# Layer 0 of a four-layer model: three low-precision sweeps and four full ones in place of two and five, and the mixture's work shared anew among them

### Which function is being tuned?

```python
def step(carry, inp):                       # 512 times, one token after another
    state, y_prev = carry
    xBC_t, dt_t, z_t = inp
    xBC = silu(xBC_t + y_prev @ W_rxbc.T)
    dtr = silu(dt_t + y_prev @ W_rdt.T)
    x_t, Bv, Cv = split(xBC)
    dt = softplus(dtr + dt_bias)
    dA = exp(dt * A)
    state = state * dA + dt * x_h * B_hn
    y = (state * C_hn).sum(-1) + D_param * x_h
    g = y * silu(z_t)
    yn = g * rsqrt(mean(g * g) + EPS) * norm_w
    return (state, yn), yn @ W_out.T

# mixture: 8 experts of hidden width 512; a token uses the one with the largest affinity
h = relu(einsum('etd,efd->etf', xn, w1) + b1)
y = x + einsum('etf,edf->etd', h, w2) + b2
gated = a * y + (1 - a) * x
out = einsum('te,etd->td', onehot, gated)

x = x + recurrence(layernorm(x)) * silu(mixture(layernorm(x)))
```

### What does the change do?

- Sweep 2 becomes a low one; four full sweeps follow, and the bound `SETTLED` is doubled. The feed in three parts remains in sweep 3 alone.
- The fill is 13, 15, 16, 6, 6, 6, 6 units, with a new place, `mid`, between the second and the third product of the log decays.
- Experts are weighed at two places of a sweep: as before after the small products, and now also between the two halves of the feedback.
- Six expert inputs instead of four are made in setup, the other two in sweep 0 ahead of the exponentials; the third part of the feedback weights comes after four inputs.
- In the last sweep the last expert is weighed and the gate summed before the feedback; the output projection runs by halves into two banks.

```diff
@@ -87,10 +87,10 @@
 PRE = (B_T, C_T, X_T[0], X_T[1])
 HN = CK * NHM
 BT_COLS = (CK - 1) * P
-START_SWEEPS = 2
-SWEEPS = 5
+START_SWEEPS = 3
+SWEEPS = 4
 W_PARTS = 3
-SETTLED = 2.0 ** -13
+SETTLED = 2.0 ** -12
 
 
 
@@ -321,12 +321,13 @@
             pool.wait_ge(s["ident_loaded"], 16)
             pool.wait_ge(s["set"], 3)
             starting_weights(pool, m, start)
-            pool.wait_ge(s["r_parts"], 3)
-            pool.tensor_tensor(m["w_r"][:, 2, :, :], w_raw, m["w_r"][:, 1, :, :], ALU.subtract).then_inc(signal["rest"], 1)
             pool.wait_ge(signal["pick_spread"], 16)
-            for e in range(FT):
+            for e in range(IN_SETUP):
+                if e == FT:
+                    pool.wait_ge(s["r_parts"], 3)
+                    pool.tensor_tensor(m["w_r"][:, 2, :, :], w_raw, m["w_r"][:, 1, :, :], ALU.subtract).then_inc(signal["rest"], 1)
                 pool.wait_ge(signal["t_ready"], e + 1)
-                pool.tensor_tensor(w["xe"][:, e, :], w["xe"][:, e, :], w["h"][:, e, :], ALU.mult).then_inc(signal["xe_done"], 1)
+                pool.tensor_tensor(w["xe"][:, e, :], w["xe"][:, e, :], w["h"][:, e, :] if e < FT else w["tmp"][e % 2], ALU.mult).then_inc(signal["xe_done"], 1)
             pool.wait_ge(s["row_mm"], 2)
             pool.memset(m["E"][:, :, 0:P], 0.0)
 
@@ -446,6 +447,8 @@
             row_moved(0)
             make_mats(act, 8, True)
             make_mats(act, 9, True)
+            for e in range(FT, IN_SETUP):
+                hidden_input(act, w, e).then_inc(signal["t_ready"], 1)
             row_moved(1)
             act.wait_ge(s["r_parts"], 2)
             act.activation(m["w_r"][:, 1, :, :], w_raw, ACT.Copy).then_inc(s["r_parts"], 1)
@@ -557,15 +560,16 @@
 
 
 MIX_FIRST = 4
+IN_SETUP = FT + 2
 UPS = NE + 1
 ALL_UPS = FT * UPS
 UNITS = ALL_UPS + NE * FT
 
 
-FILL = {0: dict(cross=4, own=5, tail=6), 1: dict(fed=1, head=3, cross=3, own=4, tail=3), 2: dict(fed=1, head=3, cross=2, own=3, tail=3),
-        3: dict(fed=1, head=2, cross=1, own=2, tail=2), 4: dict(fed=1, head=2, cross=1, own=1, tail=2), 5: dict(fed=1, head=2, own=1, tail=2),
-        6: dict(head=2, cross=1, own=1, tail=2)}
-PLACES = ("fed", "head", "cross", "own", "tail")
+FILL = {0: dict(head=2, mid=2, cross=1, own=4, tail=4), 1: dict(fed=1, head=4, mid=2, cross=2, own=3, tail=3), 2: dict(fed=1, head=5, mid=2, cross=2, own=2, tail=4),
+        3: dict(fed=1, head=2, mid=1, own=1, tail=1), 4: dict(fed=1, head=2, mid=1, own=1, tail=1), 5: dict(fed=1, head=2, mid=1, own=1, tail=1),
+        6: dict(fed=1, head=2, mid=1, own=1, tail=1)}
+PLACES = ("fed", "head", "mid", "cross", "own", "tail")
 
 
 def units(k, place):
@@ -579,13 +583,21 @@
     return [n for n in range(FT) if UPS * (n + 1) - 1 in done], [e for e in range(NE) if ALL_UPS + FT * (e + 1) - 1 in done]
 
 
-def weighable(k):
-
-    return range(max(0, units(k, "head").stop - ALL_UPS) // FT) if k in FILL else range(NE)
-
-
-def newly_weighable(k):
-    return weighable(k)[len(weighable(k - 1)) if k else 0:]
+def weighable(k, place):
+
+    return min(NE, max(0, units(k, place).stop - ALL_UPS) // FT) if k in FILL else NE
+
+
+def weighed_early(k):
+    return range(weighable(k - 1, "own") if k else 0, weighable(k, "head"))
+
+
+def weighed_late(k):
+    return range(weighable(k, "head"), weighable(k, "own"))
+
+
+def summed_in(k):
+    return range(weighable(k - 1, "head") if k else 0, weighable(k, "head"))
 
 
 PER_SWEEP = dict(dt_mm=1, pre_mm=4, dt_sum=1, dt_pre=1, pre_done=4, dtr_done=1, act_done=4, g_mm=1, bT_mm=1, bT_done=1, xT_mm=1, dt_w_done=4,
@@ -597,6 +609,7 @@
 MIXED = ("up_mm", "h_done", "down_mm", "weighted", "summed")
 ENDING = ("diff", "worst_done", "worst_mm", "out_mm", "gated", "gate_done", "scaled", "flag_done", *NORM)
 NORM_BANKS = (2, 3, 4, 5)
+OUT_BANKS = (6, 7)
 
 
 def recurrence(nc, mem, sweeps, out, w=None, loaded=None, routed=None, later=()):
@@ -694,7 +707,7 @@
                 w_r, w_rdt, Yb, av, lda, lda_upto, bT, dtx, dtxe, S, GM = (m[n] for n in (
                     "w_r", "w_rdt", "Yb", "act", "lda", "lda_upto", "bT", "dtx", "dtxe", "S", "GM"))
                 fed = k or not from_zero
-                parts = 1 if is_low(k) else W_PARTS if k < START_SWEEPS + 2 else W_PARTS - 1
+                parts = 1 if is_low(k) else W_PARTS if k < START_SWEEPS + 1 else W_PARTS - 1
 
                 def turn(to, a):
 
@@ -759,6 +772,7 @@
                         last = turn(xT_bank(c)[:, j * P:(j + 1) * P], av[:, X_T[j], chunk(c)])
                 last.then_inc(s["xT_mm"], 1)
                 log_decays(1)
+                fill(k, "mid")
                 log_decays(2)
                 log_decays(3)
                 fill(k, "cross")
@@ -821,10 +835,11 @@
                 sweep(k, m)
             if True:
                 g = sweeps[LAST]["g"]
-                need(pe, "y_done", LAST, 2)
-                for h in range(2):
-                    last = pe.matmul(ps[0][:, :], out["w_out"][:, h, :], g[:, h, :], start=(h == 0), stop=(h == 1))
-                last.then_inc(s["out_mm"], 1)
+                for q, cols in enumerate(HALVES):
+                    need(pe, "y_done", LAST, q + 1)
+                    for h in range(2):
+                        last = pe.matmul(ps[OUT_BANKS[q]][:, 0:HALF], out["w_out"][:, h, :], g[:, h, cols], start=(h == 0), stop=(h == 1))
+                    last.then_inc(s["out_mm"], 1)
                 norm_on_tensor(pe, s, mem, out["x1"], NORM_BANKS, 1)
                 pe.wait_ge(s["worst_done"], 1)
                 pe.transpose(ps[1][0:1, 0:P], out["worst"][:, :], mem["ident"][:, :]).then_inc(s["worst_mm"], 1)
@@ -858,11 +873,11 @@
                     for j in range(2):
                         keep(k - 1, j)
                 if w is not None and k == 0:
-                    for e in range(FT, NE):
+                    for e in range(IN_SETUP, NE):
                         picked_input(e)
-                for e in newly_weighable(k) if w is not None else ():
+                for e in summed_in(k) if w is not None else ():
                     add_expert(e)
-            for e in newly_weighable(LAST + 1) if w is not None else ():
+            for e in summed_in(LAST + 1) if w is not None else ():
                 if e < NE - 1:
                     add_expert(e)
             for j in range(2):
@@ -907,21 +922,19 @@
                         act.activation(m["bT"][:, :, :].rearrange("p c n -> p (c n)"), ps[4][:, 0:BT_COLS], ACT.Copy).then_inc(s["bT_done"], 1)
                     need(act, "d_mm", k, c + 1)
                     act.activation(m["decay"][:, c, :, :].rearrange("p h t -> p (h t)"), ps[D_BANK[c]][:, :], ACT.Exp).then_inc(s["decay_done"], 1)
+                filled(k, "mid")
                 filled(k, "cross")
                 for q in range(2):
                     need(act, "decay_done", k, 3 + q)
                     for j in range(2):
                         last = act.activation(own_bank(q, j), av[:, X_T[j], HALVES[q]], ACT.Copy, scale=m["d_skip"][:, j:j + 1])
                     last.then_inc(s["skip_done"], 1)
+                for e in range(IN_SETUP, NE) if w is not None and k == 0 else ():
+                    act.wait_ge(routed["xe_done"], e - 1)
+                    hidden_input(act, w, e).then_inc(routed["t_ready"], 1)
                 for q in range(2):
                     need(act, "e_mm", k, q + 1)
                     act.activation(E[:, :, PAST[q]], past(q), ACT.Exp).then_inc(s["E_done"], 1)
-                if w is not None and k == 0:
-                    for e in range(FT, FT + 2):
-                        hidden_input(act, w, e).then_inc(routed["t_ready"], 1)
-                    for e in range(FT + 2, NE):
-                        act.wait_ge(routed["xe_done"], e - 1)
-                        hidden_input(act, w, e).then_inc(routed["t_ready"], 1)
                 if w is not None and k == START_SWEEPS:
                     for j in range(2):
                         act.activation(m["Y"][:, j, :], m["Yb"][:, j, 1:], ACT.Copy).then_inc(s["y_kept"], 1)
@@ -966,7 +979,7 @@
                 dtr, dt_w, dt_abs, dt, lda, dt_end, small = (m[n] for n in ("dtr", "dt_w", "dt_abs", "dt", "lda", "dt_end", "small"))
                 Gm, decay, GM, lda_upto, dtx, dtxe, S, E, g, rs = (m[n] for n in ("Gm", "decay", "GM", "lda_upto", "dtx", "dtxe", "S", "E", "g", "rs"))
                 low = is_low(k)
-                parts = W_PARTS if k < START_SWEEPS + 2 else W_PARTS - 1
+                parts = W_PARTS if k < START_SWEEPS + 1 else W_PARTS - 1
 
                 def by_chunk(a):
                     return a[:, :].rearrange("p (c h) -> p c h", c=CK)
@@ -1006,7 +1019,7 @@
                     pre_activation(3)
                 need(dve, "small_mm", k, 1)
                 dve.tensor_copy(small[:, :], small_bank).then_inc(s["small_moved"], 1)
-                for e in newly_weighable(k) if w is not None else ():
+                for e in weighed_early(k) if w is not None else ():
```

(20 more changed lines are left out.)

### Where does the old version spend its time?

One profiled execution on the slowest core, in us unless ns is written; L12 is line 12 of the kernel. 1 busy time (PEld: TensorE's weight loads), 2 busy tenths in 40 slices (PEclk: granted clock), 3 DMA queues, 4 the chain that ended last, 5 costly groups with the idle time before them and its releaser, 6 DMA issues. The chain is left out here.

```text
span 500.9 us, 8612 instructions; the slowest of 8 cores (496.5 to 500.9 us)
## 1 busy us (share of the span) xinstructions
PE 426.0 (85%) x2874; PEld 265.0 (53%) x2874; DVE 327.9 (65%) x892; ACT 311.0 (62%) x725; POOL 182.4 (36%) x196
## 2 busy tenths in 40 slices
PE   4977679899999898998837886998998877899993
PEld 3646334455676565665522544445665342577772
DVE  4795375555767776666756364568887243999984
ACT  4588744537354555537452265749998254999993
POOL 3235341103042241407039000263630014999950
PEclk9987589799999999898986597899999988999997
DMA  7691940000000000000007862275300003600000
GB/s 202 199 309 35 269 124 0 2 0 2 0 1 1 1 1 0 1 2 0 1 4 175 217 154 87 66 164 112 86 2 3 0 21 100 132 2 3 2 3 21
DMA packets 15025, 31.39 MB, mean 63 GB/s; under 512 B 4884, under 2 KB 9316, under 8 KB 14180
## 3 DMA queue, kind: packets, MB, share of 16 engines
q1 hardware_dynamic: 14980, 30.82, 23.5%
HBM read 28.84 MB, written 1.97 MB: 62 GB/s over the span
## 5 line engine op out<-in xcount | busy, mean ns | idle before, releaser
L1664 ACT ACTIVATE l_sc<-l_sc,l_nmax 128x512 f32<-128x512 f32 (+3 forms) x128 | 81.1, 638 | 6.4 <-DVE l_nmax L1729 6.1
L1729 DVE CUSTOM_DVE_ANT_0 l_sc<-bank,l_gb 128x512 f32<-128x512 f32 (+3 forms) x128 | 71.6, 584 | 7.6 <-PE bank L1606 6.9
L1613 PE MATMUL bank<-ident,l_sc 128*128 128x128 f32 x416 | 69.3, 280 | 5.5 <-ACT l_sc L1664 4.2
L1613 PEld LDWEIGHTS bank<-ident,l_sc 128*128 128x128 f32 x416 | 47.7, 140 | 26.9 <-ACT l_sc L1664 23.5
L1697 POOL TENSOR_TENSOR l_gb<-l_position_bias,l_gate 128x512 f32<-128x512 f32 x56 | 58.0, 1063 | 8.5 <-DVE l_nmax L1729 8.5
L854 POOL TENSOR_TENSOR l_lda_upto<-l_upto,l_lda 128x512 f32<-128x512 f32 x20 | 20.2, 1039 | 103.3 <-DVE l_lda L996 103.3
L1606 PE MATMUL bank<-k_stack,q_stack 96*128 96x512 bf16 (+3 forms) x128 | 42.6, 343 | 1.0 <-DMA k_stack<-l_parts_dram_k 1.0
L1593 DVE COPY l_PT<-bank 128x512 f32<-128x512 f32 (+3 forms) x64 | 37.6, 587 | 3.4 <-PE bank L1613 3.0
L676 PE MATMUL bank<-l_xe,l_position_bias 128*128 128x512 f32 x64 | 34.5, 675 | 1.2 <-POOL l_xe L836 1.2
L1591 ACT ACTIVATE l_PT<-bank 128x512 f32<-128x512 f32 (+3 forms) x64 | 32.2, 503 | 0.0
L684 PE MATMUL bank<-l_position_bias 128*128 128x512 f32 x64 | 30.9, 594 | 0.0
(11 more groups left out here) (390 smaller groups left out, 943.3 us busy)
## 6 DMA issues: line engine op xcount, KB each, us to landing
l_position_bias<-l_bias_rows_dram SPq DMA_DIRECT2D x16, 448.0 KB, 7.3
l_position_bias<-in_w SPq DMA_DIRECT2D x2, 2048.0 KB
l_xe<-moe_pick SPq DMA_DIRECT2D x1, 2048.0 KB, 8.4
l_position_bias<-moe_coef SPq DMA_DIRECT2D x1, 2048.0 KB, 8.2
l_share<-l_share_dram SPq DMA_DIRECT2D x4, 512.0 KB, 6.2
q_stack<-l_parts_dram_q SPq DMA_DIRECT2D x2, 864.0 KB
k_stack<-l_parts_dram_k SPq DMA_DIRECT2D x6, 288.0 KB
l_parts_dram_q<-l_parts SPq DMA_DIRECT2D x6, 128.0 KB, 1.7
```

The lines of the kernel that those rows point to most:

```text
L1613: last = pe.transpose(ps[TURN_BANKS[n % NTURN]][:, j * P:(j + 1) * P], sc[:, n % RING_TILES, j * P:(j + 1) * P], mem["ident"][:, :])
L1664: act.activation(sc[:, n % RING_TILES, 0:k], sc[:, n % RING_TILES, 0:k], ACT.Exp, scale=-1.0, bias=nmax[:, n:n + 1], accum_out=rsum[:, i, ...
L1729: dve.tensor_tensor_reduce(sc[:, n % RING_TILES, 0:k], mem["ps"][SCORE_BANKS[n % NBUF]][:, 0:k], b, 1.0, 3e38, ALU.add, ALU.min, nmax[:, n ...
```

### How fast was the old version?

| | |
|---|---|
| median of 3 runs | 507.03 us (504.72 to 508.51) |
| profiled execution | 502.72 us, its slowest core's span 500.9 us |
| TensorE busy, whole span | 426.0 us (85%) |
| VectorE, ScalarE, GpSimd busy | 327.9, 311.0, 182.4 us |
| setup of layer 0 | 0 to 49.8 us |
| sweeps 0 to 6, each up to the end of its second feedback | 32.4, 26.5, 31.7, 28.1, 26.4, 27.2, 28.1 us |
| fill units in sweeps 0 to 6 | 15, 14, 12, 8, 7, 6, 6 |
| granted TensorE clock in sweeps 0 to 6 | 0.79, 0.87, 1.00, 1.00, 1.00, 0.94, 0.94 |
| end of layer 0, then the other layers | 250.2 to 261.0, 261.0 to 500.9 us |
| in setup, ScalarE's idle time before it moves the second row (39.08 us) | 3.18 us |
| in setup, GpSimd's idle time before the subtraction of the weights (40.70 us) | 6.02 us |

### What did the forecast say?

Layer 0 was taken to alternate between TensorE's work and the ScalarE and VectorE chain, its third sweep bound by TensorE. Terms 4 + 5.5 + 1.3 + 1 + 1.2 = 13 us, from 507.0 to 494, range 488.5 to 499.5.

### What happened to the run time?

Change in run time: -4.1%.

| | before | after |
|---|---|---|
| median of the timed executions | 507.77 us (504.72 to 509.78, 4 runs) | 486.88 us (485.27 to 487.95, 4 runs) |
| ratio of the times | | 0.9591, 95% interval 0.9533 to 0.9648 |
| profiled execution, span of its slowest core | 502.72 us, 500.9 us | 487.26 us, 485.5 us |
| mean over 8 cores: start of sweep 0 | 51.2 us | 51.9 us |
| mean over 8 cores: end of layer 0 | 256.2 us | 242.8 us |

The kernel is 4.1% faster, 20.9 us, where 13 were forecast. The two traced executions differ by only 15.5 us: the traced execution of before, at 502.72 us, is faster than every timed one.

The account below looks back on a forecast made before the run.

Parts of the forecast that it names:

- the base: Whole kernel: 13 us of savings were subtracted from 507.0 us, giving 494.
- Sweep 0: First sweep of layer 0: 5.5 us off 32.4, with early units in idle time and six inputs ready.
- late inputs, six units ahead of the mean square, and idle time at the start: First sweep: TensorE waits for GpSimd's inputs; six units hold the last feedback 4.44 us, now four; two units fill idle start.
- The second sweep: Second sweep of layer 0, low: keeps its length give or take half a microsecond.
- The third sweep: Third sweep of layer 0, main term: bound by TensorE at 31.7 us; low with 16 units 27.7, 4 us less.
- the fourth: Fourth sweep of layer 0: still fed in three parts, but loses two units and some weighing, 1.3 us less.
- The fifth: Fifth sweep of layer 0: lasted 26.4 us at full clock; no saving was claimed for it.
- The last two: Last two sweeps, 27.2 and 28.1 us at 0.94: spreading the fill saves 1 together if the clock doesn't fall further.
- The end of the layer: End of layer 0: gate sum moved ahead and projection by halves bring the product 1.2 us forward.
- Setup: Before sweep 0: should not grow; ScalarE has a 3.18 us hole for both inputs, GpSimd is idle for 6 us.
- The danger named for the other side: After four full sweeps: last difference exceeds doubled bound, 508 more sweeps, about 13,700 us; slower by over 1%: 0.03.

### Why the prediction missed: two terms too small, and a base without the core that sets the time

**The outcome and its cause.** The kernel went from 507.8 to 486.9 us, 20.9 less (ratio 0.9591, 0.9533 to 0.9648); 494 was forecast, with a range of 488.5 to 499.5. The direction was right and 7 us were missing. The main cause of the gain is a shorter layer 0 on the slowest core, in its first three sweeps. In a repeated trace of the kernel before, core 3, the slowest at 507.1 us (the slow core below), took 36.6, 30.6, 30.9, 27.3, 26.4, 25.6 and 33.1 us for its seven sweeps (each up to the log decay of the next, the last with the end of the layer), 210.5 in all. The slowest core after took 26.9, 26.6, 26.1, 26.2, 27.9, 26.4 and 30.4, 190.5 in all. That is 20 us: 13.7 from the first two stretches, 4.8 from the third, now in bf16, 2.7 from the last, 1.1 from the fourth, and 2.3 given back in the fifth and sixth. Of the 13.7 some 1.8 belong to the third sweep, whose feed in one part stands in the second stretch: with that sweep alone made low, the stretch took 28.8 us on a core of the same kind.

With four fill units moved to the head and the middle of sweep 0, and nothing else changed, the kernel took 498.36 us against 508.26 (ratio 0.9817, 0.9764 to 0.9870), 9.9 us less. That is not their share of the 20.9. With the early units of sweep 0 put back to one later place in the kernel after, it took only 3 us more by the ratios, and no core had the second sweep above 26.8 us. The slow cores go either way, by early units or by the rest of the change, so these gains overlap.

**The failed step: the base.** The forecast took its terms from the one trace of before, whose execution had taken 502.72 us, and subtracted them from the timed median of 507.0, as if both were the same execution. All four executions timed for this comparison were longer (504.72 to 509.78). The repeated trace shows why: some cores run sweep 0 at a granted clock of 0.77, sweep 1 at 0.83 and the last at 0.90 and take some 7 us longer for layer 0 than their neighbours, and of 30 further executions of the kernel before 27 had a core of 504 us or more (of those not traced only spans and mean clocks are known; the long cores have 0.90 or 0.91). The first trace happened to hold none: its sweep 0 had 0.80 or 0.81 on every core. The change removes this pattern, so it takes away more than a trace without it can show: 15.4 us between the slowest cores of the two first traces (500.9 and 485.5), 20.9 between the timed medians. The measured gain is 7.9 us above the 13 of the forecast: 5.5 of these are the base, the other 2.4 its terms and layer 1.

**The terms came near their sum by luck.** Cut where the forecast cut, at the end of a sweep's second feedback, layer 0 became 14.1 us shorter on the mean of the traced cores, and 13 was forecast. But the first and the third sweep gave 5.7 us more than their terms, and all the others together 4.6 less than theirs.

**Sweep 0, forecast 5.5 us less.** Right in its parts, too small in size: 8.3 us on the mean of the traced cores, 9.7 on the slow core. The forecast named late inputs, six units ahead of the mean square, and idle time at the start. All three count. Moving four units to the head and the middle of the old sweep 0 took it from 35.1 to 32.0 us; with two units fewer at its tail it took 30.1; and with six inputs made in setup instead of four 26.8. But the units at the head were priced as a use of idle time alone. With the units of head, middle and cross in one place at cross, sweep 0 took 30.0 to 31.6 us, and the clock granted in it was 0.83 or less instead of 0.94. With late inputs and early units it was 0.83 or 0.89, so each of the two lowers it. The Trainium skill, TensorE: Matmul & The Clock Gate, What's actually happening, says that "the default state is throttled, and activity releases the throttle"; the trace agrees: TensorE had been idle for 5.6 us when its first product of the old sweep 0 came, and then had 0.50 to 0.52 for two stretches of 4 us, while with units at the head it had 1.00 from the second stretch on.

The low start is not all of the slow cores' pattern. These have a second stretch at 0.50 while units run behind late inputs, where three units took 5.49 us for 4.21 on a core without the pattern. With the early units gone but six inputs made in setup, sweep 0 began at 0.53 and 0.50 after the same 5.6 us of idle time, had no second dip on the core looked at, and no core had the long second sweep. What starts the second dip on some cores and not on others stays open.

**The second sweep, forecast unchanged.** It held on the mean in the forecast's cut: 26.1 and then 26.6 us. On the slow core it was 2.1 us shorter, 28.8 and then 26.7.

**The third sweep, forecast 4 us less.** Right in its reason, too small in size. In the forecast's cut it took 31.6 us on every core, with TensorE busy for 31.3 of them, so that TensorE's work sets its length; low, with 16 units, it took 24.7 on the mean, 6.9 less, and 24.3 on six cores, where 27.7 was forecast. The forecast took the second sweep's 26.5 us as the price of a low sweep and added 1.2 for two units. That 26.5 was read on a core with the clock at 0.87; on the two cores of the same trace with 0.93 and 1.00 the second sweep took 24.7. The new third sweep ran at 1.00 on the six cores with 24.3 us, and at 0.93 on the two with 26.0.

**The four full sweeps.** 1.3 us less was forecast for the fourth, and in the forecast's cut it was 0.3 (28.1 and 27.8). The fifth was to stay and grew by 0.7: six cores instead of two have a dip in it, 27.9 us at 0.94 for 26.3 at 1.00. The last two were to save 1 us together if the clock didn't fall further, and grew by 1.6. In the seventh that is the clock: six cores instead of three have the dip, 28.1 us for 26.4. The sixth is 0.7 us longer at either clock (25.6 and 26.3 at 1.00, 27.2 and 27.9 at 0.94), with six units before and after; why was not tried. The end of the layer, forecast 1.2 us shorter, gained what it should: from the last y to the new x it takes 2.5 us for 3.9. On the slow core it had taken 5.2, as the output projection ran for 3.66 us instead of 1.98.

**Setup, forecast not to grow.** Sweep 0 began at 51.2 us on the mean before and at 51.9 after; in three further traces with the old setup it began at 51.5 to 52.4. No growth is shown.

**The later layers.** No term was given to them, and layers 2 and 3 took none: 91.3 and 96.8 us before, 91.6 and 96.7 after. Layer 1 went from 54.5 to 51.2 us on the mean of the traced cores, with the same code. Its time goes with its clock: it took 55.3 us at 0.73 on six cores before, and with the low third sweep alone 48.4 us at 0.83 on five cores. On the slowest cores it gave 1.6 us (55.2 and 53.6). Why its clock is higher was not tried.

**The danger named for the other side**, a last difference above the bound and 508 more sweeps, did not come: no trace shows a sweep after the seventh.

### What carries over to other kernels?

Set the profiled execution's own time beside the timed median before subtracting from it: if it is faster than every timed one, what sets the time may not be in the trace, and here a second trace of the unchanged kernel was worth more than a closer look at the first. On eight cores compare the slowest core's stages with its neighbours', with the granted clock beside each, and take the price of a stage from a core with the clock that you expect there. Try work that can run anywhere first where TensorE would begin a stage idle: here four products moved there took 9.9 us off, where sweep 0 itself grew only some 3 us shorter on a core without the slow pattern. What a move is worth depends on what else has changed: once the inputs came early, such products were worth 3 us in all.

### What did the runs show of the hardware that was not expected?

- The same instructions took two or three fixed lengths, by the clock: a full sweep with seven units 26.4 us at 1.00 and 28.1 at 0.94, sweep 1 of before 26.5, 28.0 to 28.4 or 30.6 us at 0.94 to 1.00, 0.88 and 0.83.
- The clock's pattern carries on: in the repeated trace of the kernel before, the three cores that had 0.77 in sweep 0 had 0.83 in sweep 1, then 1.00 in the next four sweeps, and 0.90 in the last, 3 us longer than on their neighbours. Moving four units in sweep 0 removed that too. With the third sweep alone made low, two cores went the same way in sweeps 0 and 1 (0.77 and 0.82), but a third took 36.3 us for sweep 0 at 0.82 and then 24.7 for sweep 1 at 1.00. How the last sweep is tied to the first is open.
- Layer 1, with unchanged code, took 48.4 to 55.4 us over the kernels traced here, and layers 2 and 3 stayed within 91.0 to 91.7 and 95.9 to 99.1 us, but for layer 3 on two cores of one execution (106.4 and 106.8). A change of layer 0 can so gain or lose up to 7 us behind its end. With the low third sweep alone, 6.7 us were of that kind on one core (55.1 and 48.4), and 2.5 on the slowest (52.6).
